# A spline graph convolution: the tables' block joined to the sweep, the bias add moved behind the root product, window adds interleaved, the last mean fused

## The diff under test

1. The tables' block is no longer a block of its own: its five programs are plain functions, called one after another, so each engine runs from its tables into the sweep, with semaphore waits (`sweeps_made`, `idx_made`, `weights_placed`, `agg_zero`, `agg_zero_in`, `bias_in`) in place of the meeting. Buffers are put in another order so that the early node buffers lie over `maps_r`. The zeroing of `agg` is cut anew: ScalarE clears 14,200 columns past the DMA's part instead of 10,500, VectorE the rest.
2. GpSimd's bias add of a chunk waits for the root product's sum (`summed`) instead of the turned chunk (`xt`), comes up to ten groups after the front (at the latest in the group before the closing), and VectorE waits for it at the closing instead of before the root add.
3. In VectorE's step the window adds 0, 1 and 2 have `invert` and `scale_mask` between them.
4. The mean of a chunk's last block is made and added by one operation, without `last_mean`.

```diff
-BIAS_LAG = 5
+BIAS_LAG = 10
...
-            ACT_CUTS = (DMA_END, DMA_END + 3000, DMA_END + 10500)
-            DVE_CUTS = (DMA_END + 10500, AGG_COLS)
-            block = st.enter_context(nc.Block())
+            ACT_CUTS = (DMA_END, DMA_END + 3000, DMA_END + 6800, DMA_END + 14200)
+            DVE_CUTS = (DMA_END + 14200, AGG_COLS)
...
-            @block.sync
-            def _(sp):
+            def load_tables(sp):
...
                 sp.wait_ge(maps_out, 3 * 16)
+                sp.wait_ge(sweeps_made, 1)
...
+                clear(1)
                 act.wait_ge(weights_done, 2)
...
-                clear(1)
+                clear(2)
+                act.wait_ge(sweeps_made, 1)
...
+            def gather_early(pool):
...
+                pool.wait_ge(sweeps_made, 1)
+                pool.wait_ge(idx_made, 1)
...
+                dve.wait_ge(sweeps_made, 1)
                 dve.wait_ge(idx_made, 1)
-                dve.wait_ge(agg_zero, 3)
-                dve.wait_ge(bias_in, 16)
...
+                pe.wait_ge(idx_made, 1)
+                pe.wait_ge(weights_placed, 4)
+                pe.wait_ge(sweeps_made, 1)
+
+            load_tables(nc.sync)
+            make_hats(nc.scalar)
+            gather_early(nc.gpsimd)
+            make_tables(nc.vector)
+            turn_tables(nc.tensor)
...
-                return [c for c, s in enumerate(fronts) if min(max(s + BIAS_LAG, EARLY), GRP - 1) == g]
+                return [c for c, s in enumerate(fronts) if min(max(s + BIAS_LAG, EARLY), closes[c] - 1, GRP - 1) == g]
...
                         def add_bias(c):
-                            pool.wait_ge(T["xt"], c + 1)
+                            pool.wait_ge(T["summed"], c + 1)
+                            pool.wait_ge(bias_in, 16)
...
+                            elif (c + 1) * CC * 4 > GT * MAPS * P * 4:
+
+                                sp.wait_ge(agg_zero_in, 16)
...
                                 dve.wait_ge(agg_zero_in, 16)
+                                dve.wait_ge(agg_zero, 4)
...
                         def add_root(c):
                             dve.wait_ge(T["part"], c + 1)
-                            dve.wait_ge(T["biased"], c + 1)
...
-                            nc.vector.tensor_tensor(
-                                blocks(last_mean[:], CB - DIRECT), sums_of(c)[:, DIRECT:CB, 0:C],
-                                pv_rdeg[:, DIRECT:CB].unsqueeze(2).broadcast_to([P, CB - DIRECT, C]), ALU.mult
-                            ).then_inc(T["last_mean"], 1)
+                            last = slice(DIRECT * C, CC)
+                            dve.wait_ge(T["biased"], c + 1)
+                            nc.vector.scalar_tensor_tensor(
+                                out=node[c % RING][:, last], in0=sums_of(c)[:, DIRECT, 0:C], scalar=pv_rdeg[:, DIRECT:CB],
+                                in1=node[c % RING][:, last], op0=ALU.mult, op1=ALU.add).then_inc(T["last_closed"], 1)
...
-                            dve.wait_ge(T["last_mean"], 2 * c + 1)
-                            nc.vector.tensor_tensor(nodes[:, DIRECT * C:CC], nodes[:, DIRECT * C:CC], last_mean[:], ALU.add
-                                                    ).then_inc(T["last_mean"], 1)
...
-                            if mid:
-                                invert(s - 1)
...
                             if old:
                                 add_window(s - 3, 0, starts[0])
                             if mid:
-                                scale_mask(s - 1)
+                                invert(s - 1)
                             if old:
                                 add_window(s - 3, 1, starts[1])
+                            if mid:
+                                scale_mask(s - 1)
                             if old:
                                 add_window(s - 3, 2, starts[2])
```

More of the change, by code:

```diff
@@ L141, in build_gnn @@
         tables_up = sem("tables_up")
+        sweeps_made = sem("sweeps_made")
         range_up = sem("range_up")
@@ L156, in tmp @@
                 return st.enter_context(nc.sbuf_tensor(name, shape, dt))
+            maps_r = tmp("maps_r", [GRP, GT, MAPS, P])
+            ZERO_ROW, ZERO_ROWS = 1024, 10
+            zeros = tmp("zeros", [P, ZERO_ROW])
+            w_c = tmp("w_c", [P, K, C])
             iota_i = tmp("iota_i", [P, P], I32)
@@ L164, in build_gnn @@
             attr_c = tmp("attr_c", [GRP, EG * D])
-            maps_r = tmp("maps_r", [GRP, GT, MAPS, P])
             blk_i = tmp("blk_i", [GRP, GT, P], I32)
@@ L189, in build_gnn @@
             sweeps_f = tmp("sweeps_f", [1, 1])
-            w_c = tmp("w_c", [P, K, C])
-            ZERO_ROW, ZERO_ROWS = 1024, 10
-            zeros = tmp("zeros", [P, ZERO_ROW])
             DMA_END = ZERO_ROW * ZERO_ROWS
-            ACT_CUTS = (DMA_END, DMA_END + 3000, DMA_END + 10500)
-            DVE_CUTS = (DMA_END + 10500, AGG_COLS)
-            block = st.enter_context(nc.Block())
+            ACT_CUTS = (DMA_END, DMA_END + 3000, DMA_END + 6800, DMA_END + 14200)
+            DVE_CUTS = (DMA_END + 14200, AGG_COLS)
             def turned(table):
@@ L237, in _, with make_hats @@
                 sp.wait_ge(maps_out, 3 * 16)
-            @block.scalar
-            def _(act):
+                sp.wait_ge(sweeps_made, 1)
+            def make_hats(act):
                 act.dma_start(src_idx[:, 0:EARLY * GT].rearrange("p (g t) -> p g t", t=GT),
@@ L270, in _ @@
                     nc.scalar.copy(w_bd[rows, :, rows], w_c[rows, :, :]).then_inc(weights_placed, 1)
-                clear(1)
-            @block.gpsimd
-            def _(pool):
+                clear(2)
+                act.wait_ge(sweeps_made, 1)
+            def gather_early(pool):
                 nc.gpsimd.iota(iota_i[:], pattern=[[1, P]], base=0, channel_multiplier=0).then_inc(pool_consts, 1)
@@ L280, in _, with make_tables @@
                         gather(xg_early[:, g, t * C:(t + 1) * C], src_idx[:, g * GT + t:g * GT + t + 1], early_in[g])
-            @block.vector
-            def _(dve):
+                pool.wait_ge(sweeps_made, 1)
+                pool.wait_ge(idx_made, 1)
+            def make_tables(dve):
                 done = [0]
@@ L384, in _ @@
                 step(nc.vector.tensor_tensor(sweeps_f[:], widest[:], again[:], ALU.add))
-                step(nc.vector.tensor_scalar(sweeps_i[:], sweeps_f[:], 1.0, None, ALU.add))
+                nc.vector.tensor_scalar(sweeps_i[:], sweeps_f[:], 1.0, None, ALU.add).then_inc(sweeps_made, 1)
                 nc.vector.tensor_copy(base_row[:].rearrange("p (g q) -> p g q", q=GT),
@@ L398, in _, with turn_tables @@
                 clear()
+                dve.wait_ge(sweeps_made, 1)
                 dve.wait_ge(idx_made, 1)
-                dve.wait_ge(agg_zero, 3)
-                dve.wait_ge(bias_in, 16)
-            @block.tensor
-            def _(pe):
+            def turn_tables(pe):
                 pe.wait_ge(consts_made, CONSTS)
@@ L426, in tmp @@
                 return st.enter_context(nc.sbuf_tensor(name, shape, dt))
+            node = [tmp(f"node{s}", [P, CC]) for s in range(RING)]
+            nxt = tmp("nxt", [P, CC])
             mask_at = {}
@@ L443, in build_gnn @@
             placed = [tmp(f"placed{s}", [P, GT, MAX_WIN, CW]) for s in range(2)]
-            node = [tmp(f"node{s}", [P, CC]) for s in range(RING)]
-            nxt = tmp("nxt", [P, CC])
             nrelu = tmp("nrelu", [P, CC])
@@ L450, in build_gnn @@
             deg = tmp("deg", [P, CB])
-            last_mean = tmp("last_mean", [P, (CB - DIRECT) * C])
             ps_xc, ps_n, ps_msg, ps_root = bank[0][:, 0:P], bank[1], bank[3], bank[6]
@@ L468, in build_gnn @@
                 "xt", "xt_out", "xc", "sq", "relu", "var", "std", "std_up", "rstd", "root", "biased", "part", "summed",
-                "deg", "rdeg", "mean", "last_mean", "closed")}
+                "deg", "rdeg", "mean", "closed", "last_closed")}
             landed = [sem(f"landed{s}") for s in range(SLOTS)]
@@ L563, in store_nodes @@
                             sp.wait_ge(T["closed"], c + 1)
-                            sp.wait_ge(T["last_mean"], 2 * (c + 1))
+                            sp.wait_ge(T["last_closed"], c + 1)
                             sp.dma_start(blocks_view(out, c), node_view(c)).then_inc(stored[slot], 16)
@@ L688, in invert_degree @@
                             if c:
-                                dve.wait_ge(T["last_mean"], 2 * c)
+                                dve.wait_ge(T["last_closed"], c)
                             nc.vector.reciprocal(pv_rdeg, deg[:]).then_inc(T["rdeg"], 1)
@@ L699, in mean_message @@
                             ).then_inc(T["mean"], 1)
-                            nc.vector.tensor_tensor(
-                                blocks(last_mean[:], CB - DIRECT), sums_of(c)[:, DIRECT:CB, 0:C],
-                                pv_rdeg[:, DIRECT:CB].unsqueeze(2).broadcast_to([P, CB - DIRECT, C]), ALU.mult
-                            ).then_inc(T["last_mean"], 1)
```

(8 more changed lines are left out.)

## The computation

```python
h = relu(layernorm(x))                                   # over the 32 channels
basis = 9 products of two hat functions of edge_attr     # K = 9
messages = einsum('ek,ei,kio->eo', basis, h[src], weight)
out = zeros.at[dst].add(messages) / max(degree, 1)
return x + out + h @ root_w.T + root_b
```

## The kernel as it stood

| | us |
|---|---|
| median of 3 runs | 637.17 (636.98 to 637.81) |
| profiled execution | 635.17 |
| its span in the trace | 633.4 |
| TensorE busy | 523.4 (83%) |
| VectorE busy | 503.9 (80%) |
| GpSimd busy | 435.4 (69%) |
| ScalarE busy | 352.3 (56%) |
| mean granted TensorE clock | 0.96 of full |

### One profiled run, no edit

How to read it: one execution, slowest core, us unless ns; L and a number is a source line. 1 busy time by engine, 2 the same in 40 slices (tenths; PEclk the granted TensorE clock), 3 DMA queues, 4 the chain that set the end, 5 groups by cost and what they waited for, 6 DMA issues and landing times. The chain is left out here.

```text
span 633.4 us, 14616 instructions
## 1 busy us (share of the span) xinstructions
PE 523.4 (83%) x4089; PEld 463.2 (73%) x4089; DVE 503.9 (80%) x1418; ACT 352.3 (56%) x1103; POOL 435.4 (69%) x447
## 2 busy tenths in 40 slices
PE   1119999997997988998998898979798897988971
PEld 0118999987886978877877786969697786877861
DVE  8814877776775867687888889898999988988986
ACT  5526767764664554665556565656555564555640
POOL 6735787777777777777778777887887858571200
PEclk9999999998999888999999899999989998999985
DMA  6969677664666857877897697977979878877423
GB/s 171 277 159 188 137 172 146 145 128 118 140 152 113 169 117 147 153 147 145 158 159 147 136 179 138 168 136 144 167 153 147 156 129 158 151 152 136 84 35 64
DMA packets 237151, 92.24 MB, mean 146 GB/s; under 512 B 216584, under 2 KB 222858, under 8 KB 236974
## 3 DMA queue, kind: packets, MB, share of 16 engines
q1 hardware_dynamic: 223628, 84.44, 67.3%
q0 software_dynamic: 12544, 6.45, 7.2%
q10 hardware_dynamic: 900, 0.41, 0.3%
HBM read 71.60 MB, written 14.41 MB: 136 GB/s over the span
## 5 line engine op out<-in xcount | busy, mean ns | idle before, releaser
L150 POOL DMA_INDIRECT xg<-in_x_dram,src_idx x368 | 348.2, 946 | 111.5 <-issue 110.6
L878 PE MATMUL bank<-w_bd,spread 128*128 128x128 f32 x1764 | 226.0, 285 | 5.9 <-DVE placed L632 5.4
L878 PEld LDWEIGHTS bank<-w_bd,spread 128*128 128x128 f32 x1764 | 215.6, 200 | 10.1 <-DVE placed L632 9.7
L653 DVE TENSOR_TENSOR agg<-agg,bank 128x99 f32 (+4 forms) x392 | 112.6, 287 | 47.8 <-DVE agg L653 31.0
L620 DVE SCALAR_TENSOR_TENSOR spread<-bank,maps 128x1024 f32<-128x1024 f32 x98 | 119.8, 1222 | 35.6 <-ACT spread L779 23.9
L890 PE MATMUL bank<-placed,onehot 128*128 128x198 f32 (+4 forms) x784 | 127.9, 302 | 20.0 <-DVE agg L653 19.3
L890 PEld LDWEIGHTS bank<-placed,onehot 128*128 128x128 f32 x784 | 108.6, 193 | 25.9 <-issue 11.8
L802 ACT ACTIVATE onehot<-iota_row,minus_plane 128x128 f32<-128x128 f32 x392 | 126.4, 409 | 0.0
L774 ACT ACTIVATE sq<-bank 128x128 f32<-128x128 f32 x98 | 27.2, 277 | 145.2 <-PE bank L860 144.2
L530 POOL TENSOR_TENSOR node<-node,bias 128x512 f32<-128x512 f32 x49 | 62.7, 1279 | 44.1 <-PE bank L900 43.4
L928 PE MATMUL bank<-root_t,nrelu 128*128 128x128 f32 x392 | 58.1, 293 | 24.4 <-DVE node L674 24.4
(11 more groups left out here) (107 smaller groups left out, 551.5 us busy)
## 6 DMA issues: line engine op xcount, KB each, us to landing
maps<-basis_maps SPq DMA_DIRECT2D x392, 128.0 KB
node<-in_x_dram SPq DMA_DIRECT2D x48, 256.0 KB, 5.9
out_dram<-node SPq DMA_DIRECT2D x48, 256.0 KB, 3.5
xg<-in_x_dram,src_idx POOLq DMA_INDIRECT x368
agg<-zeros SPq DMA_DIRECT2D x1, 5120.0 KB, 22.0
basis_maps<-maps_r SPq DMA_DIRECT2D x1, 1024.0 KB
basis_maps<-maps_r SPq DMA_DIRECT2D x1, 512.0 KB
attr_r<-in_edge_attr_dram ACTq DMA_DIRECT2D x1, 384.0 KB
```

What stands on the lines that cost most here:

```text
L150: return nc.gpsimd.indirect_dma_start(out=rows, out_offset=None, in_=x, in_offset=bass.IndirectOffsetOnAxis(idx, 0)).then_inc(landed, 16)
L653: nc.vector.tensor_tensor(a, a, ps_win[t][:, 0:win * CW], ALU.add).then_inc(S["win_added"], 1)
L878: last = nc.tensor.matmul(ps_msg[:, 0:GT * C], spread[g % 2][:, n, :], w_bd[:, k, :], start=(n == 0), stop=(n == K - 1))
```

## Timing with the edit

The kernel now needs 3.6% less time.

The changed kernel took 614.37 us (median, 611.13 to 617.79) against 637.08 us before on the same chip: a ratio of 0.9642, interval 0.9579 to 0.9706. On a second chip, beside the later experiments, it took 618.56 us against 637.60 us: 0.9715 (0.9670 to 0.9761). So it is some 19 to 23 us faster.

The account below looks back on a forecast made before the run. GpSimd was taken to set the pace up to about group 70, VectorE after that. Savings of 30 us (6.3, some 8 and 16) and then 10 us gave -40 us: 597 us, range 584 to 613.

Parts of the forecast that it names:

- the place of the bias add: VectorE's root add waits 22.0 us for the bias; needed only at the closing, VectorE and TensorE may follow gathers closely.
- GpSimd sets the pace in the middle: Mid-run, four gathers (5.0 us) plus bias adds average 5.7 us a group, about 522 us over 92 groups.
- The three terms up to group 70: Up to about group 70: earlier sweep start, GpSimd's early waits and closer following of the gathers, together 30 us.
- The earlier start of the sweep's gathers: Without the meeting, GpSimd's 6.3 us gap before the first gather of the sweep goes.
- The early waits of GpSimd: Early in the sweep, GpSimd's waits for the bias's input, 5.5 us and a shorter one, go: some 8 us.
- The lag: VectorE and TensorE follow the gathers closely instead of three groups later: 3 x 5.4 = 16 us.
- about three groups behind: In the kernel before, the bias wait at the root add makes VectorE stay about three groups behind the gathers.
- After that VectorE bounds ... 10 us: After about group 70 VectorE bounds; separated window adds and fused last mean save 0.35 us over some 30 steps, 10 us.
- The waits of window adds on one another: After group 70, one more pair of window adds is separated: up to 0.2 us of 31.0 us waiting.
- The fused mean: After group 70, the fused last mean saves VectorE one short operation, 0.21 us a chunk.
- The way to slower: GpSimd loses its lead; closings wait for bias adds, 63 us against some 50 saved, about 648 us; slower: chance 0.03.

## Afterwards

### Why the prediction was right in kind and too large in size

Forecast were 597 us (584 to 613); measured were 614.4 us, and 618.6 us on a second chip. Faster was right, -40 us was not: it was 19 to 23 us. The changed kernel was profiled once on each of two chips; these are its first and its second trace below.

**The main cause of the gain is the place of the bias add, and the forecast had it.** Before, GpSimd's bias add of a chunk stood two groups further on in its order than the step that needed it, and VectorE's root add waited 22.0 us for it; so VectorE had to stay behind the gathers. With the move alone the kernel took 623.6 us against 635.6 us, 12 us less, and that wait was 0.0. With the move put back and all else changed it took 629.1 us, 6.5 us less than before, and the wait was 20.0 us again.

**That GpSimd sets the pace in the middle holds only from about group 34 to group 64.** There, in the changed kernel's first trace, the gathers are half a group to one group ahead of VectorE's turn of the tile, at some 5.4 us a step, and VectorE stood 9.6 us for gathered tiles in all. Up to group 30 it does not hold: with the bias adds left out of GpSimd's work the last gather of group 30 came 10.7 us earlier and its turn 0.8 us earlier. TensorE was busy 67.6 of the 70 us from 110 to 180 us in the changed kernel, and all of the 50 us before that (second trace). Between groups 30 and 66, without the bias adds, a step took 5.0 us on the average, the length of four gathers; that the two agree is chance, as the gathers were two to three groups ahead there and no turn waited for one.

**The three terms up to group 70 were forecast as 30 us and came to 20.7 us at the turn of group 70 and 23.0 us at that of group 72.** The earlier start of the sweep's gathers, forecast 6 us, measured 5.0 us (35.52 instead of 40.47 us; 5.9 in the second trace). The early waits of GpSimd, forecast 8 us: its last gather of group 72 is 13.6 us earlier in all, 8.6 us more than the start. The lag, forecast 16 us for three groups: the gap from a group's last gather to its turn fell from 16.4 to 7.0 us at group 72, 9.4 us. These three are shares of one sum, read off one group; they were not measured apart. The mis-sized step is "about three groups behind": before the change, the lead of the gathers was one to two groups at turns 30 to 54, three only at 72.

**The step that failed is the last: "After that VectorE bounds ... 10 us".** It held that behind group 70 VectorE's work sets the step and that the change makes this work less, by adds that wait less for one another and by one short operation fewer a chunk. That VectorE's work bounds late is supported: an order that let TensorE go on earlier, with the root add ahead of the closing's mean, brought no gain (622.2 against 618.6 us). But its work did not become less. The spread is the operation with which VectorE makes a group's matmul inputs. From the spread of group 70 to that of group 97 VectorE was busy 165.4 us before and 173.1 us after, and the stretch went from 185.6 to 188.0 us (second trace; 172.2 and 189.2 in the first). The pieces:

- The waits of window adds on one another fell from 6.9 to 1.1 us in this stretch, as forecast (0.2 us a step).
- The fused mean, forecast to save 0.21 us a chunk, saved nothing here: the two operations that it replaces took 8.4 us for the 22 chunks closed there, and it took 8.5. Over the whole run its mean was 332 and 314 ns in two traces, 253 ns without bias adds, against 178 + 211 ns for the two.
- The scale of the masks rose from 6.8 to 12.8 us (11.5 in the first trace). The forecast had no term for this.

With GpSimd's bias adds left out VectorE was busy 158.3 us with the same instructions, and the stretch took 174.8 us: 14.8 us of the 173.1 are VectorE's operations standing still beside a bias add. The granted TensorE clock does not explain the shorter stretch: it was 1.00 there against 0.98, but with the root add first it was 0.99 and the stretch took 186.8 us. Some of this standing still was there before: the degrees took 7.9 us in the stretch before and 7.0 after, against 3.0 without bias adds.

In the traces of the kernel before and of the changed kernel, every scale above 0.3 us ended 0.03 to 0.06 us behind a bias add's end. There were 7 of them before and 17 and 22 in the two traces of the changed kernel; without bias adds no scale took more than 0.2 us. For the last eleven chunks the traces show why there are more: GpSimd now waits for the root sum, so its 1.28 us add begins right behind VectorE's root add, and the scale of the masks, due about a microsecond later, stands until it ends. Each of the ten scales that follow such an add took 0.63 to 0.74 us, in both traces. What sets the other meetings was not followed up. The order of the window adds matters too: with the move alone the mean scale rose from 236 to 410 ns, and with the old order and the old last mean put back into the changed kernel it was 397 ns; with the new order, in which one more add stands between root add and scale, it was 290 ns in the first trace and 320 ns in the second; without bias adds it is 171 ns.

This is how it looks late in the changed kernel's timeline (start us, duration us). First a scale that met no bias add; then a root add, the bias add that waited for it, and the scale behind them:

```profile
478.72 0.18 DVE L624 TENSOR_TENSOR scaled<-mask,rstd 128x24 f32<-128x24 f32 x1
...
515.50 0.68 DVE L687 TENSOR_TENSOR node<-node,bank 128x512 f32<-128x512 f32 x1
516.27 1.27 POOL L540 TENSOR_TENSOR node<-node,bias 128x512 f32<-128x512 f32 x1 [4.13 <-DVE node L687]
516.95 0.63 DVE L624 TENSOR_TENSOR scaled<-mask,rstd 128x24 f32<-128x24 f32 x1
```

And a bias add that waited for nothing: the degrees, 0.11 us in the next step, take 1.88 us and end 0.05 us behind it. They begin 0.55 us ahead of its recorded start; why they already stand then is not shown.

```profile
488.11 1.88 DVE L697 TENSOR_SCALAR deg<-agg 128x16 f32<-128x16 f32 x1
...
488.66 1.28 POOL L540 TENSOR_TENSOR node<-node,bias 128x512 f32<-128x512 f32 x1
...
497.78 0.11 DVE L697 TENSOR_SCALAR deg<-agg 128x16 f32<-128x16 f32 x1
```

The Trainium skill, "SBUF — State Buffer", section "SBUF: two separate sides", has the rule: VectorE and GpSimd share a port pair as "an exclusive lock, not a bandwidth split", taken by GpSimd operations and by VectorE operations in a two-port mode or, against a GpSimd operation that reads SBUF, with two SBUF inputs, and the other stands until the first is done. The trace agrees for the scale and the fused mean, which have two SBUF inputs and were held, up to 1.62 and 1.51 us in the first trace, and for the spread, which reads one input from PSUM and kept its 1.23 us beside bias adds. The degrees, held up to 1.89 us, have one SBUF input; that they ran in a two-port mode no trace here shows.

**The way to slower, GpSimd losing its lead so that every closing waits for a bias add, did not occur.** The fused mean, which now waits for the bias, shows no idle time before it (0.0 us). Its sum was also off: 63 us lost against the savings of some 50 us that it took gives 650 us, not 648, and against the forecast's own 40 us 660.

**What stays open:** what the new order and the fused mean bring together. Without both, the kernel took 621.2 us, ratio 0.9788 (0.9753 to 0.9822) against 0.9642 and 0.9715 with them on two chips. Open is also how much of the 28.7 us that leaving out the bias adds saves is GpSimd's time and how much VectorE's standing still, outside the late stretch.

### What to carry to other kernels

Where one engine's side job (here a bias add) stands in the order of a queue that paces the kernel, what counts is how far behind its place the consumer sits; move the consumer to the last point that needs the result, and the wait goes without any work being saved. Before forecasting a gain on VectorE from fewer instructions, look in the trace for short operations whose longest time is many times their median, and see what GpSimd does beside them: moving a GpSimd add so that VectorE's own signal starts it can put it on top of the same VectorE operation time after time, as in the last eleven chunks here. An early start is worth only as much as the next thing it runs into, here a table that had to be written out first.

### What was not expected of the hardware

Which operations stand still beside a GpSimd add differs by operand: between the changed kernel and the one without bias adds, the scale (two SBUF inputs) went from a mean of 320 to 171 ns, the degrees (one strided SBUF input) from 316 to 142, the fused mean from 314 to 253, while the root add (one input in PSUM) kept its 679 and 680 ns and the turn its 292 and 291 ns. Whatever its own length, a held scale, degrees or fused mean ended 0.03 to 0.06 us behind the bias add.

The granted clock differed with the waits. From 110 to 210 us (same columns as above; the clock is a mean over the stretch, 1.00 standing for 2.4 and 0.50 for 1.2 GHz) the kernel before, where VectorE stood for the bias up to 5.5 us at a time, and then the changed kernel:

```profile
110.00:210.00 100.00, 88.54 (x704) 81.62 (x703) 70.07 (x215) 57.99 (x198) 77.92 (x82) 0.94 0.63 133
```

```profile
110.00:210.00 100.00, 94.35 (x798) 87.01 (x796) 80.77 (x236) 65.54 (x223) 77.93 (x82) 1.00 0.72 150
```

TensorE did 798 matmuls instead of 704 in it, at a granted clock of 1.00 instead of 0.94, while GpSimd did the same 82 instructions. Around the longest wait, 5.5 us up to 202.2 us, the kernel before shows TensorE doing nothing from 200 to 203 us and then matmuls at half the clock:

```profile
200.00:203.00 3.00, 0.00 (x0) 0.00 (x0) 0.76 (x3) 0.00 (x0) 2.83 (x3) 1.00 0.14 24
...
206.00:209.00 3.00, 2.37 (x10) 2.38 (x11) 2.55 (x12) 1.56 (x7) 2.33 (x3) 0.50 0.64 171
...
212.00:215.00 3.00, 3.00 (x30) 3.00 (x29) 2.19 (x7) 2.04 (x9) 2.09 (x3) 1.00 0.92 218
```

So there the wait was followed by some us at half the clock, a cost beside its own length. How much of the 12 us of the moved bias add is the clock's was not separated.
